# Shared experts of the fifth and sixth group of sequences: moved from behind the expert tiles to ahead of them

## The edit

`EARLY` goes from 4 to 6. TensorE issues `shared(4)` and `shared(5)` directly behind `shared(3)` and only `shared(6)` and `shared(7)` behind the tiles; ScalarE's silu and VectorE's add of the two groups move with them, and the waits ahead of the first tile are for six adds instead of four.

```diff
-EARLY = HALF_GROUPS
+EARLY = HALF_GROUPS + 2
...
             exp_logits(1)
-            shared_silu(2)
-            shared_silu(3)
+            for g in range(2, EARLY):
+                shared_silu(g)
...
             add_shared(2, 4)
             plan(1)
-            add_shared(3, 5)
+            for g in range(3, EARLY):
+                add_shared(g, 4 + g % 2)
...
             rank(1)
             pe.wait_ge(shared_added, 2)
             shared(3, 5)
+            for g in range(HALF_GROUPS, EARLY):
+                pe.wait_ge(shared_added, g - 1)
+                shared(g, 4 + g % 2)
```

## The program it belongs to

```python
def _ffn(xn, rw, W1, W2):                      # 128 -> 256 -> 128
    ms = jnp.mean(xn * xn, axis=-1, keepdims=True)
    h = xn * jax.lax.rsqrt(ms + RMS_EPS) * rw
    return jax.nn.silu(h @ W1) @ W2
gates = jax.nn.softmax(xf @ router_w, axis=-1)          # 14 routed experts
top_v, top_i = jax.lax.top_k(gates, 2)
masked = jnp.zeros_like(gates).at[jnp.arange(N)[:, None], top_i].set(top_v)
masked = masked / (masked.sum(axis=-1, keepdims=True) + EPS)
routed = jax.vmap(...)(rms_w, w1, w2)
routed_out = jnp.einsum('end,ne->nd', routed, masked)
shared = jax.vmap(...)(rms_w_s, w1_s, w2_s).sum(0)      # 2 shared experts, every token
x = x + (routed_out + shared)
```

## Baseline

| | before |
|---|---|
| time, median of 3 runs | 812.19 us (808.79 to 819.37) |
| profiled execution, own time | 814.33 us |
| its span | 812.5 us |
| PE / DVE / ACT / POOL busy | 661.3 / 552.2 / 449.5 / 420.9 us |
| chain that ended last | PE 60%, DVE 14%, issue 9%, POOL 8%, ACT 6%, DMA 3% |

### Profiler output for the unedited kernel

One profiled execution on the slowest core, in us unless ns is written; L12 is line 12 of the kernel. 1 busy time (PEld: TensorE's weight loads), 2 busy tenths in 40 slices (PEclk: granted clock), 3 DMA queues, 4 the chain that ended last, 5 costly groups with the idle time before them and its releaser, 6 DMA issues.

```text
span 812.5 us, 25443 instructions
## 1 busy us (share of the span) xinstructions
PE 661.3 (81%) x9669; PEld 563.1 (69%) x9669; DVE 552.2 (68%) x1666; ACT 449.5 (55%) x1665; POOL 420.9 (52%) x385
## 2 busy tenths in 40 slices
PE   1566899999999987889998678973888499699980
PEld 0354678888888876777886556752676499699760
DVE  3676688888888876767776447999647266378422
ACT  2345677787787775767677645541653144244420
POOL 1263666676667666665666141114057772355274
PEclk9995889999999999999999999996878699899995
DMA  9950000000000000000000240000011254355322
GB/s 272 269 160 2 2 4 3 3 3 4 3 3 4 3 2 3 2 3 2 4 3 4 87 122 1 0 0 1 1 37 49 90 170 127 88 138 159 112 79 61
DMA packets 58610, 42.23 MB, mean 52 GB/s; under 512 B 5882, under 2 KB 53762, under 8 KB 58500
## 3 DMA queue, kind: packets, MB, share of 16 engines
q1 hardware_dynamic: 53952, 31.17, 13.4%
q0 software_dynamic: 4096, 8.40, 3.6%
q10 hardware_dynamic: 452, 1.13, 0.4%
HBM read 22.59 MB, written 18.09 MB: 50 GB/s over the span
## 4 chain that ended last, share of the span: by engine, by line
PE 60%; DVE 14%; issue 9%; POOL 8%; ACT 6%; DMA 3%; DVEq 0%; POOLq 0%; SPq 0%; ACTq 0%
PE banks L1228 7%; PE banks L1271 5%; PE banks L1532 5%; PE banks L1243 5%; PE banks L1283 5%; PE banks L1182 4%; POOL x_rows L482 4%; POOL arena_c L499 4%; PE banks L1184 3%; PE banks L1183 3%; PE banks L1251 3%; PE banks L1516 3%; PE banks L1291 3%; PE banks L1527 2%; ACT arena_b L551 2%
## 5 line engine op out<-in xcount | busy, mean ns | idle before, releaser
L416 POOL TENSOR_TENSOR arena_a<-arena_a 128x1024 f32<-128x1024 f32 x64 | 152.5, 2384 | 47.6 <-DVE arena_a L827 47.6
L551 ACT ACTIVATE arena_b<-banks,negmax 128x128 f32<-128x128 f32 (+1 forms) x512 | 168.7, 367 | 4.9 <-DVE negmax L843 4.9
L827 DVE TENSOR_TENSOR arena_a<-banks,tabs 128x1024 f32<-128x1024 f32 x128 | 150.9, 1216 | 9.3 <-PE banks L1184 6.9
L422 POOL TENSOR_TENSOR arena_b<-arena_b,rsums 128x384 f32<-128x384 f32 x128 | 103.5, 830 | 92.8 <-DVE rsums L853 92.8
L551 ACT ACTIVATION_READ_ACCUMULATOR arena_b<-banks,negmax 128x1 f32 x512 | 120.0, 234 | 0.0
L561 ACT ACTIVATE arena_b<-banks 128x384 f32<-128x384 f32 x128 | 56.7, 500 | 88.7 <-PE banks L1271 88.4
L499 POOL DMA_INDIRECT arena_c<-y_rows,dest x64 | 60.6, 948 | 67.5 <-DMA y_rows<-arena_a 41.3
L482 POOL DMA_INDIRECT x_rows<-arena_c,dest x64 | 62.4, 975 | 56.9 <-DVE dest L1068 37.7
L838 DVE TENSOR_TENSOR banks<-banks,mask_h 128x256 f32<-128x256 f32 x128 | 53.9, 421 | 43.9 <-PE banks L1251 43.8
L703 ACT ACTIVATE arena_a<-banks 128x256 f32<-128x256 f32 x90 | 34.6, 385 | 85.6 <-PE banks L1532 65.9
L1228 PE MATMUL banks<-wo_sb,arena_c 128*128 128x128 f32 x512 | 64.7, 279 | 5.9 <-ACT arena_c L569 2.7
(11 more groups left out here) (206 smaller groups left out, 1615.7 us busy)
## 6 DMA issues: line engine op xcount, KB each, us to landing
x_rows<-zeros SPq DMA_DIRECT2D x2, 2880.0 KB, 14.3
arena_a<-x_rows SPq DMA_DIRECT2D x30, 192.0 KB, 2.7
y_rows<-arena_a SPq DMA_DIRECT2D x30, 192.0 KB
xs<-in_x SPq DMA_DIRECT2D x4, 512.0 KB, 8.0
arena_b<-in_w SPq DMA_DIRECT2D x1, 2048.0 KB, 8.6
out_x<-xs SPq DMA_DIRECT2D x8, 256.0 KB, 2.4
x_rows<-arena_c,dest POOLq DMA_INDIRECT x64, 2.2
arena_c<-y_rows,dest POOLq DMA_INDIRECT x64, 2.6
```

Of the source, the lines that this page charges most:

```text
L416: nc.gpsimd.tensor_tensor(qkT[:, s % 2, a], parts[:, m % 2, 0], parts[:, m % 2, 1], ALU.add).then_inc(rope_done, 1)
L422: nc.gpsimd.tensor_tensor(blocks, blocks, rsums[:, t % 2, a].unsqueeze(2).broadcast_to([P, BLOCKS, HT]), ALU.mult)\
L551: last = nc.scalar.activation(probs[:, t % 2, a, stretch(n)], bank(S_BANK + a)[:, stretch(n)], ACT.Exp, bias=negmax[:, a, n:n + 1], accum_ ...
L827: nc.vector.tensor_tensor(parts[:, m % 2].rearrange("p u h (n t) -> p (u h) n t", t=2 * T)[:, two], raw.unsqueeze(1).broadcast_to([P, 2, G ...
```

## Expected

Taken as bound by GpSimd's scatter until 634.5 us, then the first tiles' load. Groups ending 2.5 us past the old start plus an 8.5 us read, nothing given back: 812.2 + 11.1 = 823.3 us, range 815 to 829.

## Timing with the edit

Run time went up by 0.8%.

| | before | after |
|---|---|---|
| time, median of 20 runs | 812.77 us (805.39 to 819.37) | 818.74 us (812.79 to 825.41) |
| ratio | | 1.008, 95% interval 1.0053 to 1.0107 |
| span of the profiled execution | 812.5 us | 817.5 us |

The change costs 4 to 9 us.

The account below looks back on a forecast made before the run.

Parts of the forecast that it names:

- The two groups overrun the scatter: Ahead of the first tile: two groups take 14.1 us, their add is done near 642.2, 2.5 us past the old start.
- The read of offsets was hidden and comes to light: Behind the last add: TensorE's read of 48 expert offsets, before hidden under the scatter, begins only at 642.2 us.
- The read costs 8.5 us: Ahead of the first tile: reading 48 offsets takes about 8.5 us, in proportion to a 7.51 us gap for 42.
- The delay is carried to the end: From first tile to end: TensorE is nearly always busy, so the delay of about 11 us reaches the end.
- The tail gives nothing back: Behind the tiles: removing two groups saves nothing, as the tail keeps its gathers at about 1.25 us each.
- The way to the other side: Ahead of the tiles: lower clock and dearer read add some 7 us, giving 830 us; slower by over 2%, chance 0.12.
- The way to a smaller loss: Ahead of the first tile: most of the read is cheap with data long ready, only 2.5 us remain, 815 us.

## Afterwards

### Why the prediction was right in direction and too high in size

The prediction was 823.3 us, 11.1 over before, with 815 to 829 as its range; 818.74 was measured, 6.0 over before by the medians and 4 to 9 by the interval of the ratio.

**The main cause.** The first expert tile needs two things: rows that GpSimd has scattered and SyncE has loaded, and TensorE done with the shared experts and with its read of the weight offsets. Before, the first came last, and TensorE's chain had a slack behind it. The two groups that were put ahead of the tiles make TensorE's chain the later one: from the end of the fourth group to the first tile it is 14.0 us of products, 0.7 us of the last add and 5.07 us of reading offsets, together 19.8 us, where 12.3 us stood before. The first tile is 7.5 us late, and no later stage makes up for it.

- *The two groups overrun the scatter.* Right. The prediction had 14.1 us for them, and the trace has 14.0. The slack shows in the kernel that moves a single group: its first tile was only 0.4 us late, counted from the first scatter, and by then TensorE's chain already ended last: it takes 7.0 us of products, 0.7 us of add and some 5 us of read, 12.7 us, against the 12.3 us that stood there before. With all four remaining groups moved the first tile was 14.0 us later than with two, 7.0 for each, and the time ratio was 1.0300 (1.0244 to 1.0357). The single group's ratio, 1.0039 (1.0004 to 1.0075), is too wide to show the slack by itself; that rests on the trace.
- *The read of offsets was hidden and comes to light.* Right. With the read moved to the start of the program and all else as in the changed kernel (the registers filled with zeros, which leaves out the right choice of weights for the first 48 tiles), the first tile started 0.25 us behind the last add instead of 5.07, and the ratio to before fell to 0.9982 (0.9950 to 1.0015), from 1.008. So without the read the two groups cost little that a timing can show; by the trace they would still make the first tile 2.6 us late (47.73 against 45.10 us behind the first scatter).
- *The read costs 8.5 us.* Here the prediction missed. This term was scaled by the number of registers from a gap of 7.51 us amid the tiles, 42 registers, to 48. Ahead of the first tile it measured 5.07 us, 3.4 less, which is nearly all of the difference between the 11.1 us predicted and the 7.5 of the trace. The scaling by number was not the fault: a kernel with the later read split in 20 and 22 registers showed gaps of 3.78 and 4.44 us. The fault was to carry the rate of one place over to another; per register it was 0.18 us amid the tiles and 0.11 ahead of them, because amid the tiles the second of the two loads took 5.36 us for 21 registers where those ahead of the first tile took 1.95 and 1.71 us for 24 each. No scaling was needed: the trace of the kernel before shows the same read hidden in TensorE's pause, two loads of 1.90 and 1.75 us from 628.2 us on and the last operation on registers at 632.9 us, so that the whole read ended 5.0 us behind the last add. The Trainium skill, on the page "DMA: Bandwidth & Descriptors" under "Latency and other measured facts", gives about 600 ns as the floor of such a load. An estimate from it for two loads would be 1.2 us; the two took 3.7 us here, above that floor, and the measurement decides.
- *The delay is carried to the end.* Right. From the first tile to the end it was 173.7 us after and 172.8 before.
- *The tail gives nothing back.* Right. From the last store of tiles to the end it was 51.05 us with four groups there, 50.9 with two and 50.9 with none; GpSimd's gathers, one each 1.25 us, fill it.
- *The way to the other side, two groups at the lower clock with a dearer read, 830 us.* It did not come: behind the products of the fourth group TensorE had no pause, the products of both groups took 3.60 and 3.73 us as at 2.4 GHz in the tail before, and the granted clock from 627.5 to 640 us was 1.00.
- *The way to a smaller loss, a read that is cheap once its data are long ready, 815 us.* It did not come either: the read took its 5.07 us although the offsets had been written at 622.5 us, 16 us before.

Open: the time with the read at the start is at least 1.2 us below what its trace accounts for, measured against the kernel before. The change itself measured 6.0 us by the medians, where the traces behind the first scatter account for 8.3 us (7.5 to the first tile, 0.85 behind it). And why the second load amid the tiles is slow, no run isolated.

### To carry to other kernels

Work moved into an engine's idle stretch is free only up to what really is idle: count the instructions that a profile doesn't count as busy, such as register reads behind a wait; ask it for them by their source line, and take their time at the place where they will stand. One group of 7.0 us all but fitted into a pause of 12.3 us and two didn't, because 5.7 us of the pause were already in use by the add and the read. And look at what bounds the place that the work is taken from: where a gather queue filled the tail, as here, products removed from it earned nothing.

### What the runs showed of the hardware

- A read of registers held up TensorE's queue, and cost more than its own length where TensorE was on the critical path. In the kernel that read the 48 registers ahead of the routing, TensorE was idle for 3.90 us, and then ran the routing's transposes and products at half clock. The windows of that kernel and then of the changed kernel over the same transposes and products (us, busy time of PE, PEld, DVE, ACT and POOL with instructions, clock, DMA share, GB/s):

```profile
572.63:582.97 10.34, 10.34 (x49) 10.04 (x50) 0.00 (x0) 3.67 (x5) 0.00 (x0) 0.50 0.00 1
```

```profile
567.25:575.14 7.89, 6.53 (x51) 6.18 (x50) 1.56 (x5) 5.39 (x11) 0.00 (x0) 0.88 0.00 1
```

  The granted clock is 0.50 throughout, which is 1.2 GHz, against a mean of 0.88 in the other, and the work took 10.34 us instead of 7.89. With the 4.0 us by which it began later, that is the 6.5 us that this kernel took longer from the end of the cross-attention to the first scatter. The Trainium skill says on the page "TensorE: Matmul & The Clock Gate", under "What's actually happening", that the throttled clock is the default and that activity releases it. The fall agrees with that, as it came in the idle 3.90 us; but the profile has TensorE busy for all of the 10.34 us and the clock stayed at 0.50, so a busy TensorE in the profile is no sign by itself of the full clock.
- The warmer clock at the first tile was worth little in these executions: with the read at the start of the program the first 4.8 us of tiles had a granted clock of 0.75, and in the changed kernel 0.53, but from the first tile to the end it was 172.8 us against 173.7.
- With a second load of the same registers behind the first, whose values were then unused, the program that ran held only one of the two: two register loads ahead of the first tile, as in the changed kernel, and the gap stayed at 4.94 us. To double a cost takes a look at the instructions that really ran.
- Two register loads of the same size, one behind the other, can take very different times: 1.65 and 5.36 us for 21 registers each amid the tiles, 1.95 and 1.71 us for 24 each ahead of them.
